# Four heads of every row tile first, expert tiles without a turn of the hidden layer, and sums of results moved back

## The chip, the cores and the metric

The kernel runs on one NeuronCore of a Trainium2 chip. The metric is device time in microseconds, the median of several runs of one program; a profiled execution of the same program gives the trace.

## What is computed

`x` is 8 graphs of 1024 nodes with 128 features. A layer of masked attention over each graph is added to `x`, and then a layer of 16 experts, of which each node takes its two best. Cut to what matters:

```
q, k, v = layernorm(x) @ Wq, Wk, Wv          # 8 heads of 16
w = softmax(where(adj > 0, q k^T / 4, -1e9)) # over 1024 nodes, per head
x = x + (w v) @ Wo + bo
xn = layernorm(x)
top2 = the two largest of softmax(xn @ gate_w + gate_b), scaled to sum 1
x = x + sum over top2 of gate * ((silu(xn @ w1[e]) * (xn @ w2[e])) @ w3[e])
```

## The kernel before

**Halves and passes.** The attention goes by 16 halves of 512 query rows (two to a graph). Each half has a first pass that finds every row's largest masked score, for 4 row tiles x 8 heads = 32 items: TensorE writes scores of 128 rows x 1024 keys (L826), and VectorE adds the mask and takes the maximum (L1171). Then come 64 units of the second pass: scores with the maxima folded in as further rows of the operand (L793), the mask added through an identity (L797), exponentials on ScalarE (L1041), values (L811). The first pass of half n+1 lies among the units of half n; only the first pass of half 0 has nothing beside it. The function `Order` writes the order down by hand: `first_pass_at` places the items, `ring_before` the projections of graph 1 between the first half's items (transposes xT after items 1 and 3, chunks 4 to 7 of q and k after 5, 7, 11, 15, values V after 19 and 23).

**The start.** q and k are projected in chunks c = 0 to 3 of a graph (even: q, odd: k), and each is split in three bf16 parts (`split`: cast L398, subtraction L400, cast L402, subtraction L404). Splits 0 and 2 are on VectorE, 1 and 3 on GpSimd. The parts go to DRAM and come back as packs by head (`load_first`, L415), twelve DMAs from SyncE's queue and twelve from ScalarE's: first those of heads 0 to 3 (`packs_begun`), then 4 to 7 (`packs_loaded`). Items of half 0 go row tile by row tile, all 8 heads of one and then the next, so item 4 waits for the second set. SyncE's queue then holds adjacency tiles 4 to 7 (512 KB each, two slots, a tile's load waits for the mask two tiles before it, L637 on GpSimd), loads of x, the stores of chunks 4 to 7, a zero fill of 10.4 MB, adjacency 8 and 9, and the packs of graph 1. GpSimd makes masks 4 to 7 and then splits chunks 4 to 7; ScalarE's copy of chunk 6 waits for split 4, as there are two slots.

**Expert tiles.** Routed rows stand in DRAM by expert, in 160 tiles of 128 (112 for the first six graphs, 48 for the last two). SyncE loads a tile's rows (`load_rows`, L496, a ring of 12). In step i TensorE does `up(i-1)`, `turn_rows(i)`, `down(i-3)` and `turn_hidden(i-2)`: L980 transposes the rows, ScalarE copies them (L1130), L987 multiplies them with w1 and w2 of the tile's expert (rows stationary, 512 weight columns moving, fp32), ScalarE takes silu (L1137), VectorE multiplies (L1412), L995 transposes the product in two pieces, ScalarE copies it (L1144), L1004 multiplies with w3, and VectorE scales by the gate (L1419, L1421). GpSimd sends the tile's rows to their tokens with an indirect DMA (L743), and from tile 38 on it also sends the late rows of the last two graphs (L734, 32 DMAs, four to two tiles). Expert numbers are read into TensorE's registers, eight at a time.

**Sums.** For the first six graphs `load_results(c)` (L515), c = 0 to 11, reads both experts' results of 512 tokens, and `add_results(c)` adds them to x (L1431, L1433), `store_out(c)` (L527) stores. SyncE issues `load_results(c)` after the row load of tile 136 + 2c and stores from tile 145 on; VectorE takes `add_results(c)` at the end of step 128 + 2c, in order with its other work. The last four come when all is sent. A row load of tile n waits until tile n - 12 is scaled (`y_scaled`).

Of the kernel before, what the change touches and what calls it, by code (L numbers as in the profile page):

```python
# [12 lines left out]
P = 128  # L13
# [118 lines left out]
def first_pass_at(n, u):  # L132
# [7 lines left out]
    if n + 2 < HALVES and u in LEAD:  # L140
        yield n + 2, LEAD.index(u)

# [102 lines left out]
def layer(nc, t, x, adj, wq, wk, wv, wo, bo, gate_w, gate_b, w1, w2, w3, out, groups):  # L245
# [9 lines left out]
    with ctx:  # L255
# [27 lines left out]
        silu = [cut(2 * P + p * HID, HID) for p in range(2)]  # L283
        hidden = [cut(2 * P + (2 + p) * HID, HID) for p in range(2)]
        hT = [cut(2 * P + (4 + p) * HID, HID) for p in range(2)]
# [52 lines left out]
        t_ps = [s1_ps[:, 1, p * HALF:p * HALF + HID] for p in range(2)]  # L338
# [28 lines left out]
        turned, hT_done, y_done, y_scaled = sem("turned"), sem("hT_done"), sem("y_done"), sem("y_scaled")  # L367
# [5 lines left out]
        EXPERT_TILES = sum(slots)  # L373
        OWN = 2 * groups[0].graphs
# [31 lines left out]
        def load_first(eng, w):  # L406
# [3 lines left out]
            for g, arrived in enumerate((packs_begun, packs_loaded)):  # L410
                own = slice(g * HPG, (g + 1) * HPG)
                for i in range(len(blocks)):
# [4 lines left out]
                        .then_inc(arrived, 16)  # L417

# [3 lines left out]
        def _(sp):  # L422
# [121 lines left out]
            load_first(sp, 0)  # L544
            for tile in range(4, 8):
                load_adj(tile)
# [36 lines left out]
            stored = 0  # L583
            for n in range(EXPERT_TILES):
# [22 lines left out]
        def _(pool):  # L607
# [79 lines left out]
            for c in range(1, CHUNKS, 2):  # L687
                split(pool, c)
# [84 lines left out]
        def _(pe):  # L773
# [41 lines left out]
            def first_pass(n, i):  # L815
                qt, h = i // H, i % H
# [4 lines left out]
                if n % 2 == 0 and i == (HPG if n == 0 else 0):  # L821
                    pe.wait_ge(packs_loaded, 16 * LOADS * (n // 2 + 1))
# [140 lines left out]
            def load_expert_numbers(first):  # L963

                k = first >= slots[0]
                at = first - k * slots[0]
                if at == 0:
                    pe.wait_ge(expert_known, k + 1)
                _, numbers = nc.values_load_multi_w_load_instructions(
                    groups[k].expert[0:1, at:at + LOADED], engines=(mybir.EngineType.PE,), min_val=0, max_val=E - 1,  # L970
                    skip_runtime_bounds_check_because="route() takes the least of its count and the last expert")
                for i, value in enumerate(numbers):
                    expert[first + i] = value

# [14 lines left out]
            def turn_hidden(n):  # L989
                p = n % 2  # L990
                pe.wait_ge(hidden_done, n + 1)
                if n > 1:
                    pe.wait_ge(hT_done, n - 1)
                for k in range(KH):
                    last = nc.tensor.transpose(t_ps[p][:, k * P:(k + 1) * P], hidden[p][:, k * P:(k + 1) * P], t.ident[:, :])  # L995
                last.then_inc(turned, 1)

            def down(n):
                p = n % 2
                pe.wait_ge(hT_done, n + 1)  # L1000
                if n > 1:
# [514 lines left out]
```

## Time and profile before

| | |
|---|---|
| median of 3 runs | 1518.71 us (1516.72 to 1518.97) |
| profiled execution | 1515.54 us |
| its span | 1513.8 us |
| mean granted TensorE clock | 0.966 |
| TensorE matmul busy | 1374.8 us, 91% |
| VectorE, ScalarE, GpSimd busy | 935.0, 843.4, 791.0 us |

Times in the trace are from the start of the span. An engine's busy share over all of the span mixes stages: the start (to 99 us) is paced by VectorE and by transfers, the middle by TensorE, and the expert stage (from about 1173 us) is a loop through four engines. PE is TensorE's matmuls, PEld its weight loads, DVE VectorE, ACT ScalarE, POOL GpSimd, SP SyncE.

### The profile page before, as it was taken

How to read it: one execution, taken by the hardware profiler on the slowest of the kernel's cores; microseconds unless marked ns; L12 is line 12 of the kernel's file. 1: busy time of each engine (PE TensorE's matmuls, PEld its weight loads, DVE VectorE, ACT ScalarE, POOL GpSimd, SP SyncE). 2: the span in 40 equal slices, each digit the busy share in tenths (PEclk: the TensorE clock that was granted, in tenths of full speed). 3: DMA queues.
4: the chain of work that ended last, by engine and by line, in shares of the span. 5: the costliest groups of instructions: out<-in, count | busy, mean ns of one | idle time of the engine just before them, and what ended most of it. 6: DMA issues, size and time to landing. Idle time of an engine off the chain costs nothing.

```text
span 1513.8 us, 30053 instructions
## 1 busy us (share of the span) xinstructions
PE 1374.8 (91%) x10472; PEld 756.9 (50%) x10472; DVE 935.0 (62%) x2252; ACT 843.4 (56%) x1712; POOL 791.0 (52%) x710
## 2 busy tenths in 40 slices
PE   2479999999999999999999999999995999999664
PEld 1134555555555555455555545544552666666442
DVE  4577766767676777767677776787610454444343
ACT  1425666666666666666666656655673555555322
POOL 7523653355356236534623753527777467777333
PEclk8779999999999999999999999999998999999997
DMA  6988217114511712361171227103462333332454
GB/s 161 205 308 161 57 62 119 41 55 84 102 31 66 122 36 67 69 110 36 56 113 57 66 58 123 36 15 98 136 191 90 106 99 90 91 86 72 138 164 119
DMA packets 136227, 147.49 MB, mean 97 GB/s; under 512 B 13511, under 2 KB 104274, under 8 KB 136080
## 3 DMA queue, kind: packets, MB, share of 16 engines
q1 hardware_dynamic: 125904, 127.06, 35.5%
q0 software_dynamic: 9216, 16.94, 3.3%
q10 hardware_dynamic: 960, 1.57, 0.7%
q8 instruction: 87, 1.43, 0.4%
q14 instruction: 60, 0.49, 0.1%
HBM read 96.98 MB, written 50.63 MB: 98 GB/s over the span
## 4 chain that ended last, share of the span: by engine, by line
PE 77%; DVE 6%; POOL 6%; DMA 5%; issue 4%; SPq 1%; ACT 1%; ACTq 0%; DVEq 0%; POOLq 0%
PE pv_ps L811 15%; PE st_ps L793 14%; PE st_ps L797 13%; PE s_ps L826 13%; PE s_ps L987 8%; PE st_ps L1004 4%; DMA room<-ytok_dram 3%; DVE dump L1171 2%; PE s_ps L995 2%; PE st_ps L891 1%; POOL xs_dram L679 1%; POOL xn L659 1%; DMA room<-parts_dram 1%; PE st_ps L980 1%; PE st_ps L861 1%
## 5 line engine op out<-in xcount | busy, mean ns | idle before, releaser
L1171 DVE CUSTOM_DVE_ANT_0 dump<-s_ps,room 128x1024 bf16<-128x1024 f32 x512 | 621.5, 1223 | 297.1 <-PE s_ps L826 237.7
L1041 ACT ACTIVATE hold<-st_ps 128x512 f32<-128x512 f32 x1024 | 579.5, 597 | 326.7 <-PE st_ps L797 326.7
L637 POOL TENSOR_SCALAR room<-adj_in 128x1024 bf16<-128x1024 int32 x64 | 232.3, 3630 | 369.0 <-issue 193.1
L797 PEld LDWEIGHTS st_ps<-identb,room 128*128 128x128 bf16 x4096 | 317.6, 98 | 175.7 <-issue 11.3
L793 PE MATMUL st_ps<-room 120*128 120x512 bf16 x1024 | 394.1, 385 | 8.2 <-ACT area L1096 5.6
L797 PE MATMUL st_ps<-identb,room 128*128 128x128 bf16 x4096 | 398.2, 219 | 0.0
L826 PE MATMUL s_ps<-room 96*128 96x512 bf16 x1024 | 311.7, 386 | 45.5 <-DMA room<-parts_dram 31.3
L811 PE MATMUL pv_ps<-hold 128*32 128x512 f32 x2048 | 275.9, 606 | 0.0
L793 PEld LDWEIGHTS st_ps<-room 120*128 120x128 bf16 x1024 | 100.2, 98 | 271.0 <-ACT hold L1041 196.4
L743 POOL DMA_INDIRECT ytok_dram<-room x160 | 155.9, 975 | 116.7 <-DVE room L1421 71.2
L987 PE MATMUL s_ps<-room 128*128 x320 | 177.6, 637 | 2.4 <-ACT room L1130 1.0
L1412 DVE TENSOR_TENSOR room<-s_ps,room 128x256 f32<-128x256 f32 x160 | 67.6, 423 | 145.6 <-ACT room L1137 135.3
L826 PEld LDWEIGHTS s_ps<-room 96*128 96x128 bf16 x1024 | 79.0, 99 | 63.0 <-DMA room<-parts_dram 31.7
L1004 PEld LDWEIGHTS st_ps<-room 128*128 128x128 f32 x640 | 85.4, 194 | 49.4 <-issue 49.4
L1130 ACT ACTIVATE room<-st_ps 128x128 f32<-128x128 f32 x160 | 44.3, 277 | 117.8 <-PE st_ps L980 116.5
L679 POOL DMA_INDIRECT xs_dram<-adj_in,slot x96 | 94.1, 981 | 28.7 <-issue 21.3
L1004 PE MATMUL st_ps<-room 128*128 x640 | 99.0, 278 | 1.9 <-ACT room L1144 1.9
L1144 ACT ACTIVATE room<-s_ps 128x256 f32<-128x256 f32 x160 | 61.4, 384 | 51.8 <-PE s_ps L995 36.1
L995 PE MATMUL s_ps<-ident,room 128*128 128x128 f32 x320 | 62.8, 278 | 28.0 <-DVE room L1412 28.0
L653 POOL TENSOR_TENSOR rstd<-vareps,minus_half 128x4 f32<-128x4 f32 x16 | 16.5, 1034 | 109.9 <-PE st_ps L797 78.8
L1096 ACT ACTIVATE area<-st_ps 128x512 f32<-128x512 f32 (+1 forms) x52 | 30.6, 589 | 70.8 <-POOL area L404 30.3
L1137 ACT ACTIVATE room<-s_ps 128x256 f32<-128x256 f32 x160 | 60.6, 378 | 0.7 <-PE s_ps L987 0.5
(142 smaller groups left out, 1184.3 us busy)
## 6 DMA issues: line engine op xcount, KB each, us to landing
adj_in<-in_adj_dram SPq DMA_DIRECT2D x64, 512.0 KB, 3.7
room<-parts_dram SPq DMA_DIRECT2D x84, 256.0 KB, 14.4
parts_dram<-area SPq DMA_DIRECT2D x32, 384.0 KB, 2.6
hold<-xs_dram SPq DMA_DIRECT2D x160, 65.0 KB, 1.9
room<-ytok_dram SPq DMA_DIRECT2D x32, 256.0 KB, 3.1
xs_dram<-wide SPq DMA_DIRECT2D x1, 7280.0 KB, 22.4
adj_in<-xn_dram SPq DMA_DIRECT2D x48, 128.0 KB
room<-in_L_ffn_w_dram SPq DMA_DIRECT2D x12, 512.0 KB, 4.9
```

The source lines that it names most:

```text
L637: nc.gpsimd.tensor_scalar(mask[:, mask_slot(n), q, :], adj_in[:, tile % ADJ_RING, :], 0.0, MASKED, ALU.is_le, ALU.mult).then_inc(mask_done, 1)
L679: pool.indirect_dma_start(groups[0].xs_dram[:, :], bass.IndirectOffsetOnAxis(ap=t.slot[:, tile + q, j:j + 1], axis=0), staged[:, s % STAGE ...
L743: pool.indirect_dma_start(t.ytok_dram[:, :], bass.IndirectOffsetOnAxis(ap=y[:, n % YRING, D:D + 1].bitcast(U32), axis=0), y[:, n % YRING, ...
L793: nc.tensor.matmul(out, kpack[0:AROWS, b2, h, kt * P:(kt + 1) * P], qpack[0:AROWS, b2, h, hf * HALF:(hf + 1) * HALF], start=True, stop=Fal ...
L797: last = nc.tensor.matmul(out[:, qt * P:(qt + 1) * P], mask[:, mask_slot(n), qt, kt * P:(kt + 1) * P], t.identb[:, :], start=False, stop=( ...
L811: last = nc.tensor.matmul(pv_ps[j * VW:(j + 1) * VW, :], vbuf[:, n // 2 % 2, kt, g * HPG + j, :], probs[:, (step * HPG + j) % P_RING, :], ...
L826: last = nc.tensor.matmul(s1_ps[:, k % S1_SLOTS, kk * HALF:(kk + 1) * HALF], qpack[0:SROWS, b2, h, tile * P:(tile + 1) * P], kpack[0:SROWS ...
L987: nc.tensor.matmul(h_ps[p], xT[p], w12[:, expert[n], :], start=True, stop=True).then_inc(h_done, 1)
L995: last = nc.tensor.transpose(t_ps[p][:, k * P:(k + 1) * P], hidden[p][:, k * P:(k + 1) * P], t.ident[:, :])
L1004: last = nc.tensor.matmul(y_ps[p], hT[p][:, k * P:(k + 1) * P], w3_sb[:, expert[n], k, :], start=(k == 0), stop=(k == KH - 1))
L1041: nc.scalar.activation(probs[:, u % P_RING, :], src, ACT.Exp, scale=SCALE).then_inc(drained, 1)
L1171: nc.vector.tensor_tensor_reduce(out=dump[:, k % 2, :], in0=s1_ps[:, k % S1_SLOTS, :], in1=mask[:, mask_slot(n), qt, :], scale=1.0, scalar ...
```

## The change

**First half.** `first_tile` gives the items of half 0 another order: heads 0 to 3 of all four row tiles (16 items), then heads 4 to 7. The wait for `packs_loaded` moves from item 4 to item 16. SyncE waits for all packs of graph 0 before it issues adjacency tiles 4 to 7. Split 3 moves from GpSimd to VectorE.

**Expert tiles.** The hidden layer is computed already turned: for each of four 128-column pieces, the weights are stationary and the turned rows move. As the weights' place depends on the expert, ScalarE first copies the tile's 512 columns (128x512 fp32) into one of two fixed buffers, two tiles ahead (`copy_weights`), and so reads the expert numbers too. `turn_hidden` and `copy_hidden` are gone, silu and product are in place, and `down` runs two steps behind, not three.

**Sums.** `load_results(c)` follows the row load of tile 148 + c; `add_results(c)` comes at step 142 + 1.5c, rounded up; all stores of outputs come after the last row load, the first twelve before `load_last_results`.

```diff
-XRING, YRING, LOADED, UP, DOWN = 12, 28, 8, 1, 3
+XRING, YRING, LOADED, UP, DOWN = 12, 28, 8, 1, 2
+RESULTS_AT = 24
...
+def first_tile(n, i):
+
+    if n == 0:
+        return i % (U1 // 2) // HPG, i // (U1 // 2) * HPG + i % HPG
+    return i // H, i % H
...
+        w_up = [cut(2 * P + 2 * HID + p * 2 * HID, 2 * HID) for p in range(2)]
...
@@ sync @@
             load_first(sp, 0)
+            sp.wait_ge(packs_loaded, 16 * LOADS)
             for tile in range(4, 8):
                 load_adj(tile)
...
-                at = n - (slots[0] + XRING + 12)
-                if at >= 0 and at % 2 == 0 and at // 2 < OWN:
-                    load_results(at // 2)
-                if at >= 9 and at % 2 == 1 and (at - 9) // 2 < OWN:
-                    store_out(stored)
-                    stored += 1
+                if 0 <= n - (slots[0] + XRING + RESULTS_AT) < OWN:
+                    load_results(n - (slots[0] + XRING + RESULTS_AT))
+            for c in range(OWN):
+                store_out(c)
             for c in range(OWN, HALVES):
                 load_last_results(c)
-            for c in range(stored, HALVES):
+            for c in range(OWN, HALVES):
                 store_out(c)
...
@@ gpsimd @@
-            for c in range(1, CHUNKS, 2):
-                split(pool, c)
+            split(pool, 1)
...
@@ tensor @@
-                if n % 2 == 0 and i == (HPG if n == 0 else 0):
+                if n % 2 == 0 and i == (U1 // 2 if n == 0 else 0):
                     pe.wait_ge(packs_loaded, 16 * LOADS * (n // 2 + 1))
...
             def up(n):
                 p = n % 2
                 pe.wait_ge(xrT_done, n + 1)
+                pe.wait_ge(w_placed, n + 1)
                 if n > 1:
                     pe.wait_ge(hidden_done, n - 1)
-                nc.tensor.matmul(h_ps[p], xT[p], w12[:, expert[n], :], start=True, stop=True).then_inc(h_done, 1)
+                for k in range(2 * KH):
+                    last = nc.tensor.matmul(h_ps[p][:, k * P:(k + 1) * P], w_up[p][:, k * P:(k + 1) * P], xT[p],
+                                            start=True, stop=True)
+                last.then_inc(h_done, 1)
...
-                    last = nc.tensor.matmul(y_ps[p], hT[p][:, k * P:(k + 1) * P], w3_sb[:, expert[n], k, :],
+                    last = nc.tensor.matmul(y_ps[p], hidden[p][:, k * P:(k + 1) * P], w3_sb[:, expert[n], k, :],
...
-                if 0 <= i - 2 < EXPERT_TILES:
-                    turn_hidden(i - 2)
...
@@ scalar @@
+            def copy_weights(n):
+
+                p = n % 2
+                if n > 1:
+                    act.wait_ge(h_done, n - 1)
+                nc.scalar.activation(w_up[p], w12[:, expert[n], :], ACT.Copy).then_inc(w_placed, 1)
...
             for i in range(EXPERT_TILES + 2):
+                if i % LOADED == LOADED // 2 and i + LOADED // 2 < EXPERT_TILES:
+                    load_expert_numbers(act, mybir.EngineType.Activation, expert, i + LOADED // 2)
                 if i < EXPERT_TILES:
                     copy_rows(i)
                 if 0 <= i - UP < EXPERT_TILES:
                     gate_up(i - UP)
-                if 0 <= i - 2 < EXPERT_TILES:
-                    copy_hidden(i - 2)
+                if 1 <= i + 1 < EXPERT_TILES:
+                    copy_weights(i + 1)
...
@@ vector @@
-            for c in range(0, CHUNKS, 2):
+            for c in (0, 2, 3):
                 split(dve, c)
...
-                at = i - (slots[0] + 16)
-                if at >= 0 and at % 2 == 0 and at // 2 < OWN:
-                    add_results(at // 2)
-            for c in range(OWN, HALVES):
+                at = 2 * (i - (slots[0] + RESULTS_AT + 6))
+                for c in range(added, OWN):
+                    if 3 * c <= at:
+                        add_results(c)
+                        added += 1
+            for c in range(added, HALVES):
                 add_results(c)
```

## Rows read from the trace of the kernel before

**Rows 1.** busy time of L980 alone by window: length, PE, PEld (x count), clock, DMA share, GB/s.

```profile
1252.00:1400.00 148.00, 23.44 (x86) 11.98 (x85) 1.00 0.32 85
1401.00:1477.00 76.00, 7.20 (x25) 3.65 (x24) 0.93 0.52 151
```

**Rows 2.** timeline of one expert tile: start us, us, engine, line, operation.

```profile
1188.06 0.27 PE L980 MATMUL st_ps<-ident,hold 128*128 128x128 f32 x1
...
1188.37 0.28 ACT L1130 ACTIVATE room<-st_ps 128x128 f32<-128x128 f32 x1 [0.37 <-PE st_ps L980]
...
1188.54 0.38 ACT L1137 ACTIVATE room<-s_ps 128x256 f32<-128x256 f32 x1
...
1188.79 0.30 PEld L987 LDWEIGHTS s_ps<-room 128*128 128x128 f32 x2
...
1189.75 0.27 PE L980 MATMUL st_ps<-ident,hold 128*128 128x128 f32 x1
```

**Rows 3.** the same timeline, where a projection L861 stands between two tiles.

```profile
1190.53 1.06 PE L861 MATMUL pv_ps<-wo_sb,rowsT 128*128 128x128 f32 x8
...
1191.42 1.02 PE L987 MATMUL s_ps<-room 128*128 x2
...
1192.28 0.27 PE L980 MATMUL st_ps<-ident,hold 128*128 128x128 f32 x1
```

**Rows 4.** timeline of GpSimd, first and last of 120 sends without rest.

```profile
1252.87 0.98 POOL L734 DMA_INDIRECT xs_dram<-hold,slot  x1 [0.28 <-POOL hold L762]
...
1404.60 0.97 POOL L743 DMA_INDIRECT ytok_dram<-room  x1 [0.30 <-issue]
```

**Rows 5.** timeline of VectorE, the first sum and the tiles behind it.

```profile
1405.05 0.69 DVE L1431 TENSOR_TENSOR x<-x,room 128x512 f32<-128x512 f32 x1 [2.49 <-DMA room<-ytok_dram]
...
1406.38 0.41 DVE L1412 TENSOR_TENSOR room<-s_ps,room 128x256 f32<-128x256 f32 x1
...
1407.04 0.41 DVE L1412 TENSOR_TENSOR room<-s_ps,room 128x256 f32<-128x256 f32 x1
```

**Rows 6.** chain that ended last, in order of time: start us, us, what.

```profile
1408.05 3.36 DMA room<-ytok_dram
```

**Rows 7.** page part 5, costliest groups, the weight loads of the scores.

```profile
L793 PEld LDWEIGHTS st_ps<-room 120*128 120x128 bf16 x1024 | 100.2, 98 | 271.0 <-ACT hold L1041 196.4
```

**Rows 8.** timeline of the start, all engines.

```profile
24.36 0.69 DVE L404 TENSOR_TENSOR area<-area 128x512 bf16<-128x512 f32 x1
...
28.20 1.15 POOL L404 TENSOR_TENSOR area<-area 128x512 bf16<-128x512 f32 x1
...
48.95 0.13 PEld L826 LDWEIGHTS s_ps<-room 96*128 96x128 bf16 x2 [27.05 <-DMA room<-parts_dram]
...
53.43 11.04 POOL L637 TENSOR_SCALAR room<-adj_in 128x1024 bf16<-128x1024 int32 x3 [15.02 <-DMA adj_in<-in_adj_dram]
...
58.34 0.13 PEld L826 LDWEIGHTS s_ps<-room 96*128 96x128 bf16 x2 [4.64 <-DMA room<-parts_dram]
...
59.60 1.22 DVE L1171 CUSTOM_DVE_ANT_0 dump<-s_ps,room 128x1024 bf16<-128x1024 f32 x1 [4.46 <-PE s_ps L826]
...
72.24 0.60 ACT L1096 ACTIVATE area<-st_ps 128x512 f32<-128x512 f32 x1 [7.12 <-POOL area L404]
...
83.17 1.08 PEld L899 LDWEIGHTS st_ps<-w_in,area 128*128 128x128 f32 x8
...
94.50 0.08 DVE L1171 DVE_READ_ACCUMULATOR2_ANT rowmax<- 128x1 f32 x1
```

**Rows 9.** page part 6, DMA issues: KB each, median us to landing.

```profile
adj_in<-in_adj_dram SPq DMA_DIRECT2D x64, 512.0 KB, 3.7
```

**Rows 10.** timeline of VectorE, the first item of half 2.

```profile
153.34 1.22 DVE L1171 CUSTOM_DVE_ANT_0 dump<-s_ps,room 128x1024 bf16<-128x1024 f32 x1
```

**Rows 11.** busy time of all engines in one window; then clock, DMA share, GB/s.

```profile
140.00:144.00 4.00, 4.00 (x35) 1.78 (x33) 3.14 (x5) 2.28 (x4) 1.27 (x1) 1.00 0.52 176
```

**Rows 12.** timeline of GpSimd at the end, its last send.

```profile
1495.31 0.97 POOL L743 DMA_INDIRECT ytok_dram<-room  x1 [0.44 <-issue]
```

More of the change, by code:

```diff
@@ L282, in layer @@
         xT = [cut(p * P, P) for p in range(2)]
-        silu = [cut(2 * P + p * HID, HID) for p in range(2)]
-        hidden = [cut(2 * P + (2 + p) * HID, HID) for p in range(2)]
-        hT = [cut(2 * P + (4 + p) * HID, HID) for p in range(2)]
+        hidden = [cut(2 * P + p * HID, HID) for p in range(2)]
+        w_up = [cut(2 * P + 2 * HID + p * 2 * HID, 2 * HID) for p in range(2)]
         y = cut(MASKS * SLOT + PACK, YRING * (D + 1)).rearrange("p (r c) -> p r c", r=YRING)
@@ L337, in layer @@
         h_ps = [s1_ps[:, 0, p * HALF:(p + 1) * HALF] for p in range(2)]
-        t_ps = [s1_ps[:, 1, p * HALF:p * HALF + HID] for p in range(2)]
         x_ps, y_ps = st_ps[:, 0, 0:P], [st_ps[:, 1 + p, 0:D] for p in range(2)]
@@ L366, in layer @@
         h_done, silu_done, hidden_done = sem("h_done"), sem("silu_done"), sem("hidden_done")
-        turned, hT_done, y_done, y_scaled = sem("turned"), sem("hT_done"), sem("y_done"), sem("y_scaled")
+        w_placed, y_done, y_scaled = sem("w_placed"), sem("y_done"), sem("y_scaled")
         y_sent = [sem(f"y_sent{r}") for r in range(Y_SEMS)]
@@ L417, in load_first, with load_expert_numbers @@
                         .then_inc(arrived, 16)
+        def load_expert_numbers(eng, kind, expert, first):
+            k = first >= slots[0]
+            at = first - k * slots[0]
+            if at == 0:
+                eng.wait_ge(expert_known, k + 1)
+            _, numbers = nc.values_load_multi_w_load_instructions(
+                groups[k].expert[0:1, at:at + LOADED], engines=(kind,), min_val=0, max_val=E - 1,
+                skip_runtime_bounds_check_because="route() takes the least of its count and the last expert")
+            for i, value in enumerate(numbers):
+                expert[first + i] = value
         block = ctx.enter_context(nc.Block())
@@ L961, in _ @@
             expert = {}
[L963 to L973, printed above, removed]
             def turn_rows(n):
@@ L992, in turn_hidden @@
                 if n > 1:
[L993 to L1001, printed above, removed]
                     pe.wait_ge(y_scaled, 2 * (n - 1))
                 for k in range(KH):
-                    last = nc.tensor.matmul(y_ps[p], hT[p][:, k * P:(k + 1) * P], w3_sb[:, expert[n], k, :],
+                    last = nc.tensor.matmul(y_ps[p], hidden[p][:, k * P:(k + 1) * P], w3_sb[:, expert[n], k, :],
                                             start=(k == 0), stop=(k == KH - 1))
@@ L1130, in copy_rows @@
                 nc.scalar.activation(xT[p], x_ps, ACT.Copy).then_inc(xrT_done, 1)
+            expert = {}
+            def copy_weights(n):
[3 more added lines that the diff above has]
+                nc.scalar.activation(w_up[p], w12[:, expert[n], :], ACT.Copy).then_inc(w_placed, 1)
             def gate_up(n):
@@ L1409, in multiply @@
                 dve.wait_ge(silu_done, n + 1)
-                if n > 1:
-                    dve.wait_ge(turned, n - 1)
-                nc.vector.tensor_tensor(hidden[p], h_ps[p][:, HID:], silu[p], ALU.mult).then_inc(hidden_done, 1)
+                nc.vector.tensor_tensor(hidden[p], h_ps[p][:, HID:], hidden[p], ALU.mult).then_inc(hidden_done, 1)
             def scale_y(n):
@@ L1439, in _ @@
             routing = route(1)
+            added = 0
             for i in range(EXPERT_TILES + DOWN):
```

27 lines of the change are left out of this document (12 added, 15 removed).

## The prediction

> **What bounds the kernel now.** I read the profiled run in four steps. First the tile count in two stretches of the expert stage [rows 1]: the transpose of a tile's rows (L980) stands 86 times in the 148 us from 1252 to 1400, which is 1.721 us a tile, but only 25 times in the 76 us from 1401 to 1477, which is 3.04 us a tile, and there the granted clock falls from 1.00 to 0.93. So the last third of the expert stage runs at little more than half its pace. Second, the timeline of one tile in the fast stretch [rows 2, 3], to see what closes its loop. Third, GpSimd's queue [rows 4] and the sums of the results on VectorE and their transfers [rows 5, 6], to see what the slow stretch waits for. Fourth, the start [rows 8], where VectorE's first pass is the path, and the wait for packs that holds it. The middle, from about 100 to 1170 us, is not touched by the change and I count it as moved, not changed.
>
> **Results and sums.** In the slow stretch VectorE stands in order: after tile 125 it waits for the first pair of result tiles, which SyncE issues only after a row load that itself waits for VectorE (y_scaled, 12 tiles back). One such lap is issue, 3.36 us of transfer, two additions, two tiles [rows 5, 6]. Twelve laps make the 76 us. The 25 tiles of that stretch at the fast pace take 25 x 1.721 = 43 us [rows 1], so the laps cost 33 us. The change sends the loads off one a tile from row 148, that is when tile 136 is scaled (VectorE's step 138), and adds the first at step 142, the rest at two in three steps, the last (number 11) at step 159 of 161. The distance is four steps, 6.9 us, against a transfer of 3.36 us; for number 4 on, a load waits for the sum four before it, and that leaves six steps. Behind a waiting SyncE stand only row loads, which run twelve tiles ahead. What the sums cost when they don't wait: VectorE needs 1405.05 to 1406.38, so 1.33 us, for a pair of additions and 0.66 us for a tile's three operations (1406.38 to 1407.04) [rows 5]. Three steps with two sums take 3 x 0.66 + 2 x 1.33 = 4.64 us against three tiles of 1.72 = 5.16 us: it fits, at 90%. A second sum in a row pushes the next multiply by about 0.5 us, and the down matmul that reads it had nearly that much to spare. I take +1 us, from 0 to +10, since the transfers crowd (see the rivals). Sum: -33 + 1 = **-32 us**.
>
> **The expert tile.** Removed per tile: two hidden transposes on TensorE and ScalarE's copy of them (L1144). Added: a ScalarE copy of 128x512 weights, and the up projection becomes four matmul calls with 128 moving columns instead of one with 512. TensorE's own work gets less, but is it the bound? Row L980 starts at 1188.06, ScalarE copies the turned rows from 1188.37, and the weight load of the up matmul (L987) begins at 1188.79 [rows 2]: turn to up is 0.73 us through ScalarE. From there to the next L980 it is 0.96 us, and 0.73 + 0.96 = 1.69 us is the whole tile. The transposes and the down matmuls lie inside those 0.73 us, so taking transposes out frees nothing: the loop turn, copy, up, turn stays. What changes is its other half. Where the up matmul isn't held, after other work, it takes 1191.42 to 1192.28 = 0.86 us [rows 3]; held it takes 0.96, so 0.10 us of weight load lies bare behind the wait. Four calls are eight fp32 instructions; the projection L861 has eight of the same shape and takes 1190.53 to 1191.42 = 0.89 us [rows 3]. So the new tile is 0.73 + 0.89 + 0.10 = 1.72 us against 1.69. One thing comes back: reading the expert numbers costs (1.721 - 1.69) x 8 = 0.25 us each eight tiles now, and TensorE now has a gap, its work being 13 instructions (8 up, 4 down, 1 turn) of 0.111 us = 1.44 us of 1.72, which covers it. Average 1.73 against 1.721, 160 tiles: **+2 us**. The unknown is the bare weight load, and a third wait in front of it: from -0.10 (load hidden) to +0.10 a tile, -16 to +18 us.
>
> Could ScalarE be late? Its tile is 0.28 + 0.38 + 0.60 us (the last from a 128x512 copy) [rows 2, 8] = 1.26 us of 1.72. The weight copy is for the tile after next and the next rows' copy comes 0.4 us after it ends. It now reads expert numbers too, behind the same slack. Nothing.
>
> The row behind the 0.10: of the score matmul's weight loads the page says that 196.4 us of their idle time ended with ScalarE's emptying of a bank, which the weights don't need but the matmul's output does [rows 7]. A weight load here stands behind its matmul's waits. The Trainium skill (TensorE: Matmul & The Clock Gate, Step-by-step) says that TensorE's queue pulls weight loads ahead of running matmuls, so the next weights load while this tile's matmul runs. By that the new up matmul, whose weights lie ready before its rows, would lose the 0.10 us; by the row it would not. It is the first rival.
>
> GpSimd: from 1252.87 it never rests until 1404.60 and issues 120 indirect transfers, 1.275 us each [rows 4]. It owes 154 (122 results, 32 late rows) from there, so its last can't start before 1252.87 + 153 x 1.275 = 1448. My last send comes at 1495.31 - 5 + 2 - 32 - 1 = 1459, with that floor moved to 1443 by the start: 16 us of air. TensorE is at most 61/1.72 - 16 = 20 tiles ahead while the late rows go (48 sends of 1.275 us), and the y ring holds 28.
>
> **The start.** Split 3 moves from GpSimd, where it ends at 29.35, to VectorE. Its last operation takes 1.15 us on the one and 0.69 on the other [rows 8], and it has two of these and two casts: the subtractions alone save 0.9 us, all four by the same ratio 1.5. I take 1.2 (0.5 to 1.5): packs are issued 1.2 us sooner, the first four heads land at 47.8, not 48.95. Now VectorE runs four units and then stops for 4.46 us, from 55.14: item 4 starts at 59.60, since the rest of the packs lands at 58.34 [rows 8]. With the first four heads of all four row tiles there are 16 items, 18 us of work, and the masks of rows 2 and 3 are there long before. Item 4 then starts when item 3 ends, 55.1 - 1.2 = 53.9 instead of 59.60: -5.7 us, and the rest takes its 35 us as before (59.60 to 94.58).
>
> What the added wait queues: SyncE holds adjacency tiles 4 to 7 until the packs have landed. Tile 4 could be masked from 53.43 [rows 8]. The packs land at about 54.5 now (tiles 4 and 5, 1 MB, are no longer in their way), the tile 3.7 us later by [rows 9]: masks 4 to 7 and the splits behind them on GpSimd slide by about 5 us. Split 4 releases ScalarE's copy at 72.24, now 77.6; the last V projection waits for that copy's bank and stood at 83.17, now wanted at 77.5. So TensorE waits about 1 us there, before 9 of VectorE's items. The zero fill, adjacency 8 and packs of graph 1 slide 5 us too. These packs are wanted at unit 52 of the first half, where VectorE took its item at 153.34 [rows 10]: 148 in the new time. The DMA share is down to 0.52 between 140 and 144 [rows 11], so the backlog in which they stand was gone at about 141: 146 now. It holds, with 2 us. Sum: -5.7 + 1 = **-5 us**, from -7 to 0: a stall of the V projection or of these packs could eat all of it.
>
> **The end.** After the last send SyncE loads 8 result tiles and then stores 8, four of them outputs that were ready earlier; 1495.31 to the end is 18.5 us [rows 12]. Now the first twelve outputs go ahead of the last loads, so 4 stores remain, and the last tile has one hand-over less. -3 us, from -5 to 0.
>
> **Sum.** -32 + 2 - 5 - 3 = -38 us. The profiled run took 1515.54 us (span 1513.8): 1477.5. The median of the runs is 1518.71, 3.2 above it, so I say 1481.
>
> **Rivals.** (a) The weight load is not bare: the tile is 1.62 us, -16 us more; GpSimd's floor moves to 1248 - 4 + 195 = 1439 and is just not reached. 1481 - 18 = 1463. For it: the new weights lie ready; against it: [rows 7]. 0.20. (b) The late loads still make VectorE wait: in the last 24 tiles 6.3 MB of results, 3.1 MB of outputs, 1.6 MB of rows and 1.6 MB of y move, and [rows 1] has 151 GB/s at a share of 0.52, so 290 GB/s at full: 43 us against 41 us of tiles. Then -20 instead of -32: 1493. 0.16. (c) The third wait and the copied weights put 0.08 us more in the loop: 1.80 us a tile, 13 us more: 1494. 0.12. (d) The other side: ScalarE's queue becomes the loop, since the weight copy is in order before the next rows' copy. It would have to take 38 us more over 160 tiles, 0.24 us each, so from a ScalarE tile of 1.96 us on the kernel is slower; it has 1.26 us of work. At 2.05 us a tile it would be 1481 + 53 = 1534. 0.04. (e) The change doesn't do what it says at the start, because the V projection and the packs of graph 1 wait as long as was won: 1486, inside my range, counted with the forecast.
>
> **Numbers.** Forecast 0.46 (1474 to 1488), (a) 0.20, (b) 0.16, (c) 0.12, (d) 0.04, and 0.02 that nothing moves. The range for 8 in 10 reaches from (a) to (b) and (c): 1459 to 1500. A difference under 0.2% (3 us) can't be told from none here. Faster 0.94, within 0.02, slower 0.04.
>
> **What would show it.** L980's spacing: 1.72 us right, 1.62 rival (a), over 1.8 (c) or (d). In the last 24 tiles no wait of the sums (L1431 now) for a transfer. VectorE's fifth item starts within 1 us of the fourth's end; its last ends near 89.5. SyncE's last group has 4 stores. A L980 spacing set by the weight copy would make the prediction wrong most.

## The result, and the profile after

| | before | after |
|---|---|---|
| median | 1518.84 us (1516.72 to 1519.19) | 1466.87 us (1465.08 to 1469.37) |
| profiled execution, its span | 1515.54, 1513.8 us | 1465.08, 1463.3 us |
| mean granted clock | 0.966 | 0.968 |

The ratio is 0.9662 [0.9641, 0.9682]: 52 us faster, where 38 were forecast. The time lies in the range (1459 to 1500), 14 us under the predicted 1481. In the lines below, L980 of before has become L984, L987 L993, L1130 L1127, L743 L759, L1171 L1175, L1431 L1433.

First the expert stage, by the row transposes alone (window, length, TensorE and its weight loads with counts, clock, DMA share, GB/s), which answers to [rows 1]:

```profile
1245.00:1400.00 155.00, 25.62 (x94) 13.52 (x94) 1.00 0.32 87
1400.00:1420.00 20.00, 3.27 (x12) 1.73 (x12) 1.00 0.72 211
1420.00:1443.00 23.00, 3.55 (x13) 1.86 (x13) 1.00 0.95 276
```

In the fast stretch a tile now takes 155 / 94 = 1.649 us, where it took 1.721. In the last 43 us it takes 43 / 25 = 1.72 us, where it took 3.04, and the clock stays at 1.00, its upper level. The 25 tiles that took 76 us take 43: that is the forecast's figure for the laps that go. The sums no longer hold anything up before the last results. This is VectorE's list of waits (what waited, for what, us in all, times, longest):

```profile
DVE x L1433 <- DMA room<-ytok_dram: 8.1, 2, 7.2
```

The same list of before has 50.6 us in 14 times for this wait, and these last two are behind the last send. SyncE's queue, its first two pairs of late results and its last groups (start, length of the group, count at the end):

```profile
1407.61 0.92 SPq L534 DMA_DIRECT2D room<-ytok_dram  x2
1408.72 0.42 SPq L515 DMA_DIRECT2D hold<-xs_dram  x1
1409.18 1.00 SPq L534 DMA_DIRECT2D room<-ytok_dram  x2
...
1449.37 5.01 SPq L542 DMA_DIRECT2D room<-ytok_dram  x8
1454.42 5.70 SPq L546 DMA_DIRECT2D out_dram<-x  x4
```

The first pairs stand one tile apart, the later ones about 2.7 us (1412.77 to 1434.01 are eight intervals), as each waits for the sum four before it. At the end four stores remain.

Second one expert tile, the timeline that answers to [rows 2]:

```profile
1300.03 0.27 PE L984 MATMUL st_ps<-ident,hold 128*128 128x128 f32 x1
...
1300.34 0.28 ACT L1127 ACTIVATE room<-st_ps 128x128 f32<-128x128 f32 x1 [0.57 <-PE st_ps L984]
...
1300.67 0.97 PEld L993 LDWEIGHTS s_ps<-room 128*128 128x128 f32 x8
1300.67 1.16 PE L993 MATMUL s_ps<-room 128*128 128x128 f32 x8
...
1301.67 0.27 PE L984 MATMUL st_ps<-ident,hold 128*128 128x128 f32 x1
...
1302.38 0.97 PEld L993 LDWEIGHTS s_ps<-room 128*128 128x128 f32 x8 [0.19 <-ACT room L1127]
...
1303.38 0.27 PE L984 MATMUL st_ps<-ident,hold 128*128 128x128 f32 x1
```

From the transpose to the up matmul it is 0.64 us, not 0.73, and from there to the next transpose 1.00 us, where 0.89 + 0.10 was forecast. The weight load still starts only when the rows are copied. The third transpose follows at 1.71 us, the one tile in eight behind the reading of expert numbers: there the hop is 0.71.

Third GpSimd, the first of its late sends, two near the end and the last (answers to [rows 4, 12]); between them VectorE's copy L1423, the last operation of a tile's scaling:

```profile
1246.50 0.98 POOL L750 DMA_INDIRECT xs_dram<-hold,slot  x1 [0.28 <-POOL hold L778]
...
1439.68 0.14 DVE L1423 COPY room<-hold 128x1 f32<-128x1 f32 x1
1440.66 1.34 POOL L759 DMA_INDIRECT ytok_dram<-room  x1 [0.64 <-issue]
1441.66 0.14 DVE L1423 COPY room<-hold 128x1 f32<-128x1 f32 x1
1442.64 0.97 POOL L759 DMA_INDIRECT ytok_dram<-room  x1 [0.64 <-issue]
...
1446.88 0.97 POOL L759 DMA_INDIRECT ytok_dram<-room  x1 [0.30 <-issue]
```

154 sends stand from 1246.50 to 1446.88, 1.310 us each on average. Up to 1399.47 they come every 1.275 us and GpSimd is behind the tiles: the send at 1399.47 starts 8.9 us after its tile is scaled. But it catches up. From 1427.54 on, each of the last 13 sends starts 0.83 to 1.13 us after the end of its own tile's scaling (1439.82 to 1440.66, 1441.80 to 1442.64), and the kernel before shows the same 0.83 us where GpSimd clearly waits for the tiles. This is its last copy there, and the send of [rows 12] starts at 1495.31:

```profile
1494.34 0.14 DVE L1421 COPY room<-hold 128x1 f32<-128x1 f32 x1
```

So at the end the tiles pace the sends. The profile writes "issue" beside these waits, which hides it. After the last send it is 16.4 us to the end of the span, where it was 18.5 [rows 12].

Fourth the start, all engines (answers to [rows 8]):

```profile
49.43 1.22 DVE L1175 CUSTOM_DVE_ANT_0 dump<-s_ps,room 128x1024 bf16<-128x1024 f32 x1 [18.23 <-issue]
...
54.32 1.22 DVE L1175 CUSTOM_DVE_ANT_0 dump<-s_ps,room 128x1024 bf16<-128x1024 f32 x1
...
75.14 1.23 DVE L1175 CUSTOM_DVE_ANT_0 dump<-s_ps,room 128x1024 bf16<-128x1024 f32 x1 [1.28 <-issue]
...
76.93 0.60 ACT L1093 ACTIVATE area<-st_ps 128x512 f32<-128x512 f32 x1 [18.09 <-POOL area L411]
...
77.98 2.04 PEld L915 LDWEIGHTS st_ps<-w_in,area 128*128 128x128 f32 x8 [0.28 <-issue]
...
90.79 0.18 DVE L1184 TENSOR_SCALAR negmax<-rowmax 128x32 bf16<-128x32 f32 x1
```

VectorE's fifth item starts at 54.32, right behind the fourth, where it started at 59.60: 5.3 us sooner. But its maxima are ready at 90.79, and in the kernel before at 94.62: 3.8 us sooner. The other 1.5 us go between. VectorE waits three times there, 3.0 us in all (1.28 us at 75.14 is the longest), where the kernel before has two such waits of 2.4 us. The rest are smaller delays.

### The profile page after: what moved, and what is told of

It is laid out like the page before. It is cut to its first block, busy times and chain, and to the rows that moved or that the text cites. A ratio compares the mean times of both kernels' runs of the same rounds, so it can differ in the third digit from the quotient of the medians.

```text
span 1463.3 us, 30959 instructions
## 1 busy us (share of the span) xinstructions
PE 1357.0 (93%) x11112; PEld 816.5 (56%) x11112; DVE 939.0 (64%) x2256; ACT 864.8 (59%) x1712; POOL 790.6 (54%) x706
## 4 chain that ended last, share of the span: by engine, by line
PE 75%; POOL 8%; DMA 6%; issue 4%; DVE 4%; SPq 2%; ACT 1%; ACTq 0%; POOLq 0%; DVEq 0%
PE pv_ps L827 14%; PE st_ps L809 14%; PE st_ps L813 13%; PE s_ps L842 12%; PE s_ps L993 10%; PE st_ps L1003 4%; DMA room<-parts_dram 3%; POOL xs_dram L696 2%; POOL xn L676 1%; PE st_ps L907 1%; DVE dump L1175 1%; PE st_ps L984 1%; PE st_ps L877 1%; SPq L573 1%; PE st_ps L861 1%
## 5 line engine op out<-in xcount | busy, mean ns | idle before, releaser
L1175 DVE CUSTOM_DVE_ANT_0 dump<-s_ps,room 128x1024 bf16<-128x1024 f32 x512 | 622.4, 1224 | 297.4 <-PE s_ps L842 183.7
L759 POOL DMA_INDIRECT ytok_dram<-room x160 | 158.1, 988 | 66.9 <-issue 34.7
L993 PE MATMUL s_ps<-room 128*128 128x128 f32 x1280 | 185.0, 288 | 2.7 <-ACT room L1127 1.1
L993 PEld LDWEIGHTS s_ps<-room 128*128 128x128 f32 x1280 | 156.3, 192 | 19.8 <-ACT room L1127 5.0
L1127 ACT ACTIVATE room<-st_ps 128x128 f32<-128x128 f32 x160 | 44.3, 277 | 99.5 <-PE st_ps L984 95.0
L1136 ACT ACTIVATE room<-room 128x512 f32 x160 | 101.1, 632 | 0.5 <-issue 0.5
L1143 ACT ACTIVATE room<-s_ps 128x256 f32<-128x256 f32 x160 | 60.7, 379 | 1.3 <-PE s_ps L993 1.3
```

The lines of the kernel that those rows point to most:

```text
L759: pool.indirect_dma_start(t.ytok_dram[:, :], bass.IndirectOffsetOnAxis(ap=y[:, n % YRING, D:D + 1].bitcast(U32), axis=0), y[:, n % YRING, ...
L993: last = nc.tensor.matmul(h_ps[p][:, k * P:(k + 1) * P], w_up[p][:, k * P:(k + 1) * P], xT[p], start=True, stop=True)
L1136: nc.scalar.activation(w_up[p], w12[:, expert[n], :], ACT.Copy).then_inc(w_placed, 1)
L1175: nc.vector.tensor_tensor_reduce(out=dump[:, k % 2, :], in0=s1_ps[:, k % S1_SLOTS, :], in1=mask[:, mask_slot(n), qt, :], scale=1.0, scalar ...
```

## The experiments

**The three parts alone.** Each is the kernel before with one part of the change. The start:

```diff
-                qt, h = i // H, i % H
+                qt, h = first_tile(n, i)
...
             load_first(sp, 0)
+            sp.wait_ge(packs_loaded, 16 * LOADS)
...
-            for c in range(0, CHUNKS, 2):
+            for c in (0, 2, 3):
                 split(dve, c)
```

> The kernel before with the change of the start alone (order of the first half's items, SyncE's wait for the packs, split 3 on VectorE). Theory, from the trace of the changed kernel: the start gives 3.8 us (its second pass begins at 94.9 instead of 98.7) and nothing behind it reacts, so 1515 us in these runs, -3 to -5. Rival: what is won at the start is given back at the packs of graph 1 or in the expert stage, where GpSimd is close to the bound: 0 to -1 us.

1514.64 us, ratio 0.9973 [0.9961, 0.9985]: 4.1 us faster by the ratio, 3.0 by the medians, span 1509.3. Forecast was 5. VectorE's copy behind the maxima starts at 90.92 here, at 96.24 in the kernel before, so all of the 5.3 us at the fifth item arrives. The start has the same edits as in the full change, but not the same granted clock. Here is the window from 65 to 80 us, in the full change and then in this kernel (length, busy time of PE, PEld, VectorE, ScalarE, GpSimd with counts, clock, DMA share, GB/s):

```profile
65.00:80.00 15.00, 13.02 (x38) 5.89 (x37) 12.59 (x22) 0.60 (x1) 13.98 (x11) 0.56 1.04 271
65.00:80.00 15.00, 10.87 (x43) 4.75 (x42) 13.95 (x25) 0.60 (x1) 14.09 (x11) 0.88 1.02 269
```

The sums:

```diff
-                at = n - (slots[0] + XRING + 12)
-                if at >= 0 and at % 2 == 0 and at // 2 < OWN:
-                    load_results(at // 2)
-                if at >= 9 and at % 2 == 1 and (at - 9) // 2 < OWN:
-                    store_out(stored)
-                    stored += 1
+                if 0 <= n - (slots[0] + XRING + RESULTS_AT) < OWN:
+                    load_results(n - (slots[0] + XRING + RESULTS_AT))
...
-                at = i - (slots[0] + 16)
-                if at >= 0 and at % 2 == 0 and at // 2 < OWN:
-                    add_results(at // 2)
+                at = 2 * (i - (slots[0] + RESULTS_AT + 6))
+                for c in range(added, OWN):
+                    if 3 * c <= at:
+                        add_results(c)
+                        added += 1
```

> The kernel before with the loads, sums and stores of the results moved back, nothing else. The prediction's term: -32 for the laps and -2 of the 3 at the end, so 1485 us. Rival (crowding, not laps): the same bytes in the last 24 tiles keep VectorE waiting, -20 us or less, 1499.

1481.06 us, ratio 0.9753 [0.9733, 0.9773]: 36.6 us faster. By windows of the row transposes (columns as above) and VectorE's wait for results:

```profile
1252.00:1400.00 148.00, 23.44 (x86) 11.97 (x85) 1.00 0.32 84
1401.00:1440.00 39.00, 5.99 (x22) 3.10 (x22) 1.00 0.58 167
```

```profile
DVE x L1429 <- DMA room<-ytok_dram: 8.4, 2, 7.0
```

The first window is that of before to the tile. The second has 1.77 us a tile where 3.04 stood, so the laps are gone, and rival (b), the loads that are late again, is refuted.

The tiles:

```diff
-XRING, YRING, LOADED, UP, DOWN = 12, 28, 8, 1, 3
+XRING, YRING, LOADED, UP, DOWN = 12, 28, 8, 1, 2
...
+                nc.scalar.activation(w_up[p], w12[:, expert[n], :], ACT.Copy).then_inc(w_placed, 1)
...
-                nc.tensor.matmul(h_ps[p], xT[p], w12[:, expert[n], :], start=True, stop=True).then_inc(h_done, 1)
+                for k in range(2 * KH):
+                    last = nc.tensor.matmul(h_ps[p][:, k * P:(k + 1) * P], w_up[p][:, k * P:(k + 1) * P], xT[p],
+                                            start=True, stop=True)
+                last.then_inc(h_done, 1)
```

> The kernel before with the new expert tile alone; loads and sums of results stay in their laps. Theory: 1.64 us a tile instead of 1.72 over the some 126 tiles ahead of the laps gives 10 us, the laps themselves are set by SyncE and VectorE and stay near 6.2 us for two tiles: 1507 us. Rival (GpSimd is the bound anyway): the sends of results are behind at tile 112 and the loads of results start later, then -5 us at most, 1513. By the term of the prediction (+2 us) it would be 1520.

1478.87 us, ratio 0.9743 [0.9721, 0.9765]: 38.8 us faster, four times what was expected. The three parts sum to some 79 us where the change gives 52, so two of them take away the same thing. SyncE's queue, pairs of result loads, and VectorE's wait for them:

```profile
1393.17 1.03 SPq L526 DMA_DIRECT2D room<-ytok_dram  x2
...
1401.03 1.23 SPq L526 DMA_DIRECT2D room<-ytok_dram  x2
```

```profile
DVE x L1428 <- DMA room<-ytok_dram: 18.2, 11, 6.8
```

The laps are about 3.9 us (1393.17 to 1401.03 are two of them), no longer 76 / 12 = 6.3, and the wait is 18.2 us, no longer 50.6. The tile edit has a side that I had not costed: `down` runs two steps behind, not three, so VectorE has scaled one tile more when it comes to a sum, and it is this scaling that releases the row load in front of the result loads.

**One step of the sums.** On the kernel before, the additions come one step later, then eight steps later; nothing else is changed.

```diff
-                at = i - (slots[0] + 16)
+                at = i - (slots[0] + 17)
```

> The kernel before; only VectorE's sums come one step later (step 129 + 2c for 128 + 2c). Loads and stores are untouched. The new tile alone gained 38.8 us where 10 were expected, and its lag of two steps for three (DOWN) makes VectorE scale tile 124, and so release the load, one step ahead of where it did. Theory: that step is what shortened the laps; then this one number does it in the old tile too, laps of about 4 us for 6.2, 12 of them, -22 to -28 us, about 1493 us. Rival (the quicker tile itself shortened them): -3 us at most, 1514.

```diff
-                at = i - (slots[0] + 16)
+                at = i - (slots[0] + 24)
```

> The kernel before; VectorE's sums come eight steps later (136 + 2c), loads as before. Theory (laps): each load has nine steps, no sum waits for its transfer, tiles stay near 1.72 us in the last third, the whole -33 us of the prediction's term: about 1484 us. Rival (the transfers crowd or the sums' own time is what costs): the waits stay, -20 us or less.

One step gives 1489.14 us (29.6 less than before on the same chip) and eight steps 1482.98 (35.7 less), one run each. The wait for results falls to 19.5 and to 7.9 us. So 30 of the 33 us of laps hang on one step of VectorE's order: an addition must not stand ahead of the scaling that its own load waits for.

**The same step taken back from the tile edit.** The tile edit alone, with additions one step earlier, so that VectorE stands at the same tile as before.

```diff
-                at = i - (slots[0] + 16)
+                at = i - (slots[0] + 15)
```

> The expert tile of the change alone, with VectorE's additions one step earlier than before (15 for 16). The tile edit also has VectorE scale y two steps behind, not three, and so it stands one tile further when it comes to the additions; with 15 it stands at the same tile as in the kernel before. Theory A (the laps were shortened by this one step alone): the laps are back, pairs of result loads 5.5 to 6.2 us apart, the additions wait 40 to 50 us for transfers in all, and the total is 1503 to 1515 us, the tile's 12 us or less under the kernel before. Theory B (the laps became shorter because tiles are shorter): it stays near the 1479 us that the tile edit alone gave.

1510.53 us, ratio 0.9955 [0.9939, 0.997]: the laps are back. Windows of the row transposes and VectorE's wait:

```profile
1252.00:1400.00 148.00, 23.99 (x88) 12.63 (x88) 1.00 0.34 89
1401.00:1477.00 76.00, 7.44 (x24) 3.96 (x24) 0.83 0.49 143
```

```profile
DVE x L1428 <- DMA room<-ytok_dram: 48.6, 14, 6.8
```

Tiles are shorter in the first window (88 for 86), and 32 of the 38.8 us are gone. The overlap of the two parts is this one step. Of the tile's own gain, 11.0 us by the next experiment, 6.8 us arrive while the laps stand; these have 24 tiles in 76 us, at a clock of 0.83, where the kernel before has 25 at 0.93.

**The tile edit inside the change.** The changed kernel with the expert tile of before; it is the start and the sums together.

```diff
-XRING, YRING, LOADED, UP, DOWN = 12, 28, 8, 1, 2
+XRING, YRING, LOADED, UP, DOWN = 12, 28, 8, 1, 3
 RESULTS_AT = 24
...
-                for k in range(2 * KH):
-                    last = nc.tensor.matmul(h_ps[p][:, k * P:(k + 1) * P], w_up[p][:, k * P:(k + 1) * P], xT[p],
-                                            start=True, stop=True)
-                last.then_inc(h_done, 1)
+                nc.tensor.matmul(h_ps[p], xT[p], w12[:, expert[n], :], start=True, stop=True).then_inc(h_done, 1)
...
+            def turn_hidden(n):
```

> The changed kernel with the expert tile of before (two hidden transposes, ScalarE's copy of them, one up matmul of 512 moving columns), with the new start and the new order of results and sums. It prices the tile edit inside the change, where the laps of loads and sums are gone already. Theory A (the tile is 0.09 us shorter, and its large gain when done alone, 38.8 us, came from the laps that it shortened in passing): the starts and the sums add, 4.1 + 36.6 = 40.7 us, so 1518 - 41 = 1477 to 1478 us, 11 to 12 us above the changed kernel, with the transposes of rows at 1.72 us again from 1250 to 1400. Theory B (the tile edit is worth more by itself, in some stage I have not looked at): 1485 us or more. Theory C (GpSimd's queue takes most of what the shorter tile gives): 1470 us or less.

1476.14 us, ratio 0.9726 [0.9706, 0.9746], span 1474.3. So without laps the tile edit is worth 1474.3 - 1463.3 = 11.0 us by the spans, (0.9726 - 0.9662) x 1518 = 9.7 by the ratios. The row transposes of this run:

```profile
1245.00:1400.00 155.00, 24.54 (x90) 12.69 (x90) 1.00 0.32 85
```

90 for 94 in the same window. The sum closes by spans: 4.5 (start) + 34.4 (sums with the end) + 11.0 (tiles) = 49.9 against 1513.8 - 1463.3 = 50.5.

**What bounds the tile: TensorE's queue, or the hop through ScalarE?** The kernel before with one hidden transpose instead of two from the third tile on.

```diff
-                for k in range(KH):
+                for k in range(KH if n < 2 else 1):
                     last = nc.tensor.transpose(t_ps[p][:, k * P:(k + 1) * P], hidden[p][:, k * P:(k + 1) * P], t.ident[:, :])
```

> The kernel before, with one hidden transpose for each tile instead of two (from tile 2 on the second piece is stale: that part of the hidden layer is left out). Theory of the prediction: the loop turn of rows, ScalarE's copy, up is 0.73 us and the transposes lie inside it, so the rows' transposes (L980) stay 1.69 us apart. Rival: TensorE's own queue is the loop in the kernel before, and the hop through ScalarE needs 0.64 us as the changed kernel shows (1300.03 to 1300.67): then 1.69 falls to 1.58 to 1.60 us.

1514.50 us, one run. The timeline of a tile:

```profile
1300.73 0.27 PE L980 MATMUL st_ps<-ident,hold 128*128 128x128 f32 x1
1301.04 0.28 ACT L1130 ACTIVATE room<-st_ps 128x128 f32<-128x128 f32 x1 [0.75 <-PE st_ps L980]
1301.46 0.30 PEld L987 LDWEIGHTS s_ps<-room 128*128 128x128 f32 x2
...
1302.42 0.27 PE L980 MATMUL st_ps<-ident,hold 128*128 128x128 f32 x1
```

Still 0.73 + 0.96 = 1.69 us, and 86 transposes in the 148 us from 1252, as in [rows 1]. Transposes taken out free nothing in the tile, as the prediction had it. The total is 3.2 us under the median of the kernel before although the tile is the same, so a single run's total is not read to 3 us here.

**What is in the hop?** The kernel before with expert 0's weights for every tile, so that the up matmul reads a fixed place instead of one given by a register.

```diff
-                nc.tensor.matmul(h_ps[p], xT[p], w12[:, expert[n], :], start=True, stop=True).then_inc(h_done, 1)
+                nc.tensor.matmul(h_ps[p], xT[p], w12[:, 0, :], start=True, stop=True).then_inc(h_done, 1)
```

> The kernel before, but the up projection takes the weights of expert 0 for every tile (the choice of the expert is left out of it), so the operand's place is no longer read from a register. Theory: between the end of ScalarE's copy and the up matmul 0.14 us pass in the kernel before and 0.05 in the changed one because of that operand's address; then the hop falls from 0.73 to 0.64 and rows' transposes stand 1.60 us apart, not 1.69. Rival: the 0.09 us come from weights that are themselves what ScalarE just wrote (rows stationary): then 1.69 stays.

```profile
1300.11 0.27 PE L980 MATMUL st_ps<-ident,hold 128*128 128x128 f32 x1
1300.42 0.28 ACT L1130 ACTIVATE room<-st_ps 128x128 f32<-128x128 f32 x1 [0.59 <-PE st_ps L980]
1300.77 0.30 PEld L987 LDWEIGHTS s_ps<-room 128*128 128x128 f32 x2
...
1301.74 0.27 PE L980 MATMUL st_ps<-ident,hold 128*128 128x128 f32 x1
```

The hop is 0.66 us and the tile 1.63, with nothing else changed. From the end of ScalarE's copy to the weight load it is 1300.77 - 1300.70 = 0.07 us; with the register it is 1188.79 - 1188.65 = 0.14 [rows 2]. So 0.07 of the hop's 0.73 us was the register's. In windows it is 89 transposes for 86, 1.663 for 1.721. The total is 1514.66 us, one run, 4 less than before, where 160 shorter tiles would give 9. The laps stand in this kernel (from 1401 to 1477 it has 23 tiles for 25) and may have taken the rest; one run doesn't show it.

**The hop out of the loop.** The changed kernel with `up` one step later, so that a tile no longer waits for its own copy.

```diff
-XRING, YRING, LOADED, UP, DOWN = 12, 28, 8, 1, 2
+XRING, YRING, LOADED, UP, DOWN = 12, 28, 8, 2, 3
...
-                if 1 <= i + 1 < EXPERT_TILES:
-                    copy_weights(i + 1)
+                if 1 <= i < EXPERT_TILES:
+                    copy_weights(i)
```

> The changed kernel with the up projection two steps behind the turn of the rows (UP 2, DOWN 3, the weights' copy one step later), so ScalarE's copy is no longer in TensorE's loop. Theory: the changed tile is 0.64 of hop and 1.00 of up; without the hop it is TensorE's own 13 instructions, 1.44 to 1.50 us. But GpSimd issues its 154 sends without rest, 1.31 us each, so its last moves only by what the first 38 tiles win: -5 to -8 us against the changed kernel, 1459 to 1462 us. Rival 1: GpSimd isn't the bound and the end follows the tile, -20 us, 1447. Rival 2: the hop isn't what sets the tile, 1.63 stays, 1467 or a little more.

1465.23 us (1461.65 to 1469.11), ratio to before 0.9641 [0.9622, 0.966]. The interval overlaps that of the change, 0.9662 [0.9641, 0.9682], so no gain is shown. The windows of the row transposes, then GpSimd's last send:

```profile
1245.00:1400.00 155.00, 27.54 (x101) 14.50 (x101) 1.00 0.35 92
1400.00:1420.00 20.00, 3.27 (x12) 1.72 (x12) 1.00 1.04 315
1420.00:1440.00 20.00, 1.63 (x6) 0.86 (x6) 0.92 0.88 253
```

```profile
1451.17 0.97 POOL L759 DMA_INDIRECT ytok_dram<-room  x1 [0.30 <-issue]
```

Tiles are faster (155 / 101 = 1.53 us) and the last row transpose comes 12.8 us earlier (1428.39 for 1441.15), but GpSimd's last send is not earlier: 1451.17 for 1446.88. This profiled execution is the longest of the four, so times are compared within it. The end of the last tile's scaling shows where the bound is:

```profile
1433.97 0.14 DVE L1423 COPY room<-hold 128x1 f32<-128x1 f32 x1
```

Its send starts 17.1 us later, where in the changed kernel it starts 1.1 us later. So in this kernel the queue of sends is the bound, and in the changed kernel it is not yet. The expected 1459 to 1462 us lie 3 us or more under the median: the expectation took 1.31 us for a send, but the 21 intervals from 1400.77 to 1431.84, with GpSimd some 20 us behind the tiles, average 1.48 us.

**The two smaller edits of the start**, each undone in the changed kernel: the adjacency's wait, then the place of split 3.

```diff
             load_first(sp, 0)
-            sp.wait_ge(packs_loaded, 16 * LOADS)
             for tile in range(4, 8):
                 load_adj(tile)
+            sp.wait_ge(packs_loaded, 16 * LOADS)
```

> The changed kernel without the wait of adjacency tiles 4 to 7 for the packs: SyncE issues them at once again, and waits only behind them. My theory (the wait buys little by itself, since 16 items now hide the packs, and it costs TensorE about 1 us at the last V projection): packs land 3 to 4 us later, masks 4 to 7 are about 5 us earlier, TensorE does not wait for the chunk copy, VectorE still starts its fifth item when its fourth ends; the second pass starts within 1 us of 94.9. Rival (the wait is what protects the packs): VectorE stands between two items for 1 us or more, and the second pass starts at 96 or later.

```diff
-            split(pool, 1)
+            for c in range(1, CHUNKS, 2):
+                split(pool, c)
...
-            for c in (0, 2, 3):
+            for c in range(0, CHUNKS, 2):
                 split(dve, c)
```

> The changed kernel with the split of chunk 3 back on GpSimd, as in the kernel before. My theory (the packs are issued when the last split is done): the packs are issued near 29.8 again instead of 28.75, VectorE takes its first item about 1 us later, and the second pass starts at 95.9 instead of 94.9. Rival (it moves nothing, since the packs' transfer has air): within 0.3 us of 94.9.

1464.19 and 1468.65 us, one run each; the change's own runs spread as far (1465.08 to 1469.37), so I read the start in the traces alone. Without the adjacency's wait:

```profile
48.69 1.23 DVE L1175 CUSTOM_DVE_ANT_0 dump<-s_ps,room 128x1024 bf16<-128x1024 f32 x1 [17.78 <-issue]
...
70.95 0.60 ACT L1093 ACTIVATE area<-st_ps 128x512 f32<-128x512 f32 x1 [12.84 <-POOL area L411]
...
77.22 2.04 PEld L915 LDWEIGHTS st_ps<-w_in,area 128*128 128x128 f32 x8 [0.27 <-issue]
...
90.06 0.18 DVE L1184 TENSOR_SCALAR negmax<-rowmax 128x32 bf16<-128x32 f32 x1
```

ScalarE's copy comes 6 us sooner, and the V projection and VectorE's maxima 0.76 and 0.73 us sooner, exactly as much as VectorE's first item (48.69 for 49.43). So the wait gives nothing here once 16 items cover the packs, and the late copy costs nothing either. With split 3 on GpSimd:

```profile
51.11 1.23 DVE L1176 CUSTOM_DVE_ANT_0 dump<-s_ps,room 128x1024 bf16<-128x1024 f32 x1 [16.02 <-issue]
...
90.94 0.18 DVE L1185 TENSOR_SCALAR negmax<-rowmax 128x32 bf16<-128x32 f32 x1
```

The packs are issued at 30.08 for 28.75 and the first item is 1.7 us later, but the maxima only 0.15 us: VectorE waits twice for TensorE between 54 and 91 us (2.1 us) where the changed kernel waits three times (3.0 us). The rival's number came in, but not by air in the packs' transfer. The granted clock differs here too. From the fifth item to the maxima it is 36.5 us in the two traces with a clock of 0.54 and 0.56 from 65 to 80 us (the one without the adjacency's wait and the full change), and 34.9 to 35.0 us in the three with 0.82 to 0.90 (this one, the start alone, the kernel before).

## Why the prediction was right, and where it was wrong

**Results and sums: right.** The term was -32, the end -3; the sums alone, which hold both, gave 36.6 us by the medians and 34.4 by the spans. The lap was rightly read: the 25 tiles went from 76 to 43 us, and the wait for transfers is gone from them. The additions cost little, as forecast (+1): 25 tiles at 1.72 us for 1.65 are 1.8 us at most. What it did not see is how thin the cause of the laps is. One step of VectorE's order is worth 29.6 us, and so the tile edit cures the laps by itself too.

**The expert tile: wrong, by 13 us of the 14.** The step that failed is "turn to up is 0.73 us through ScalarE", carried unchanged into the new tile: 0.73 + 0.89 + 0.10 = 1.72. It measured 0.64 + 1.00 = 1.64. The loop (turn, copy, up, turn) held, as the kernel with one transpose shows, and so did the second half: eight instructions and a bare weight load were forecast at 0.99 us and took 1.00. The hop did not hold, because the old matmul took its weights' place from a register and the new one reads a fixed buffer. The experiment with expert 0 shows 0.07 of the 0.09 us; 0.02 stays open. I had costed `copy_weights` as ScalarE's work and never asked what it takes off the waiting engine. The new tile is 0.08 to 0.09 us under the forecast's 1.72, which is the 13 us of the miss. Against the kernel before it is 0.05 us shorter (1.64 for 1.69), 8 us in 160 tiles. Reading the expert numbers gives 3 more: it cost 0.25 us in eight tiles and now costs about 0.1 (one tile of 1.71 to 1.75), where the forecast had it covered altogether. By the windows both are 160 x (1.721 - 1.649) = 11.5 us, and in the span 11.0, against the +2 forecast.

**Rival (a)** gave 1463, nearer to 1467 than the forecast's 1474 to 1488, and the time lies in the range only because the range reached as far as this rival. That is luck, as its main step didn't happen. It said that the weights would be loaded ahead of the rows' copy. In the tile above, L993's weight load starts at 1300.67 with its matmul, 0.05 us after the rows' copy ends, though its weights were ready earlier. The rule of the Trainium skill (TensorE: Matmul & The Clock Gate, Step-by-step), by which the queue pulls weight loads ahead of matmuls in flight, isn't borne out here for a load whose matmul waits for a semaphore: 1.00 - 0.89 = 0.11 us stays bare. The other step of rival (a), that GpSimd's floor is just not reached, came true. Rivals (c) and (d) are refuted by the spacing of 1.64; ScalarE's weight copies have a mean of 632 ns, near the 0.60 taken.

**GpSimd: right that it is not the bound, with less air than forecast.** "16 us of air" supposed a last send at 1459 and a floor of 1443. The floor is 1246.50 + 153 x 1.275 = 1441.6, and the last send came at 1446.88, as the tiles were shorter: 5 us of air. GpSimd had caught up with the tiles at 1427.54, and behind that the tiles pace the sends. One more step towards shorter tiles, `up` a step later, used the air up.

**The start: size off by 1 us, one step wrong.** The -5.7 at the fifth item was 5.3. The expected wait of the V projection for ScalarE's copy, priced at 1 us, isn't there: with the copy 6 us sooner the projection comes no sooner than the items do. What ate 1.5 us in the full change are delays of VectorE's items among the projections. "The rest takes its 35 us as before" held only in the traces with the higher granted clock from 65 to 80 us (34.9 to 35.0 us at 0.82 to 0.90), and with 0.54 to 0.56 it took 36.5. All five traces sort this way, so the clock is the likely cause; that it is the cause, and why the same edits drew another clock, was not tried. The packs of graph 1 and the zero fill, 5 us later, cost nothing that shows.

**The end** gave 18.5 - 16.4 = 2.1 us, for 3.

## What to carry to other kernels

When an edit gives a waiting matmul another kind of operand, don't carry the old latency between its release and its issue over: take it from a row where that kind of operand stands, and ask what a copy on another engine takes out of the loop. When a part also shifts an engine's order by one step, look up which wait of that engine stands right behind: one step was worth 30 us here, and the parts alone summed to some 79 us for a change of 52. To see whether an engine is the bound, compare the start of each of its instructions with the end of what it needs (1.1 us in the changed kernel, 17 us with `up` a step later), not the gaps in its queue. And compute its floor with the interval that its instructions have under the load of the new stage, not of the old one.

## What the runs showed of the hardware that was not expected

A matmul whose moving operand is addressed by a register started its weight load 0.14 us after ScalarE's copy ended; with a fixed address 0.07, and in the changed kernel 0.05 (1300.62 to 1300.67). GpSimd's indirect sends, 1.275 us apart through 120 intervals at 87 GB/s, stood 1.48 us apart on average in the kernel with `up` a step later, from 1400.77 to 1431.84, in a stretch with 253 to 315 GB/s. Their own spans rose from 0.97 to as much as 1.39 us, while GpSimd was 19 us or more behind the tiles, so this is not a wait for tiles. Whether the load on the DMA engines does it, or something else in that stretch, such as VectorE's additions, was not tried.
